# A four-layer attention chain on one core: the first layer of the next two items runs one turn ahead, inputs arrive transposed, two feed-forward weight pairs share a slot

## The chip, the cores and the metric

The kernel runs on one NeuronCore of a Trainium2 chip. The metric is the device time of one execution in microseconds (us), lower is better.

## What is computed

For each of 32 items the inputs are `x` and `ctx`, both 256 rows of 256 features, float32. Four layers follow each other:

- Layer 0 (the code's passes L0A and L0B, half of the heads each): cross attention with 16 heads of 64, queries from `x`, keys and values from `ctx`, masked by a per-item 256x256 mask; then output projection, residual with `x`, layer norm.
- Layer 1 (L1): attention with 16 heads of 16, keys and values from `ctx`, a per-item key mask; projection, residual, norm, a feed-forward of 1024 with ReLU, norm.
- Layer 2 (L2): the same attention with a QKV projection, projection, residual, norm.
- Layer 3: norm, self attention (SA) under a shared mask, norm, cross attention with `ctx` (CA), norm, a second feed-forward of 1024, residual.

```python
scores = jnp.einsum('bhqd,bhkd->bhqk', Q, K) / np.sqrt(DH)
attn   = softmax(where(mask, -inf, scores))
x      = layernorm(einsum('bhqk,bhkd->bqhd', attn, V) @ Wo + bo + x)
ff     = relu(x @ w1 + b1) @ w2 + b2
```

## The kernel before

All weights are loaded once and stay in SBUF (the on-chip memory). The 32 items are taken in 16 turns of a hardware loop, two items (two "streams", s = 0 and 1) in each. Every stream has its own buffers (`q_st`, `k_st`, `k_wide`, `inner`, `v_aug`, `x_t`, `y_t`, `ctx_t`), so both can be anywhere in the chain at once.

A turn is a list of 454 steps, each with a kind, a stream, a pass and a number. Threads of steps (per stream: the main line, the products that follow the scores, the key and value projections) are merged by the string `ORDER` (line 120), written out by hand or by a planner ahead of time. Every engine walks through the same list and runs its part of each step. An engine never goes back: when its part of a step has to wait on a semaphore, everything behind it in the list waits too. That is also true of the queue of SyncE (SP), which issues all DMAs.

The kinds, with their lines:

- `CT`, `XT` (684 to 689, 845 to 848): TensorE turns the loaded `ctx` and `x` (they arrive with tokens in partitions) so that features lie in partitions; ScalarE copies them out. The loads are lines 441 and 443.
- `K0`, `Q0`, `V0` (702 to 725): layer 0's projections, ScalarE writes the rounded part, VectorE (967) the remainder.
- `S0` (592): scores of two heads for all queries in one of the two big PSUM buffers `wide`; VectorE takes the maximum (1003), `P0` on ScalarE the exponential (826) and on VectorE the scaling (1013), `TP` turns the probabilities (700), `PV0` multiplies by values (624), `C0` copies out (839).
- `O`, `LNa`, `LNb`, `F1`, `F2`: output projection, the two halves of a layer norm (each with a turn on TensorE at line 570), feed-forward. Their matmuls are at line 562. A norm goes TensorE, VectorE, GpSimd (531), VectorE (1047), TensorE, ScalarE.
- `K`, `Q`, `V` of the later layers; SP restacks keys and queries by DMA (472 and 488) into `k_wide` and `q_st`.
- `X` (676): scores for the maximum alone, read by VectorE (987); `MT` turns the maxima; `E` (653): scores again, exponential on ScalarE (817, 814); `PV` (588), `C`, `N` (760, 994).
- `OUT` (789, 917): TensorE turns the result back, ScalarE adds a flag, SP stores it (500).

`X`, `E` and `S0` share the two `wide` buffers in the order of the list; everything else shares three small banks `misc` in turn. Step n may start only when the user of its buffer two units before (or three uses before) is done:

```python
pe.wait_ge(wide_free[w].sem, wide_free[w].at(i, e // 2))      # S0, line 599
b = u % BANKS                                                 # misc, line 632
```

In the list of before the turn begins with layer 0 of both items side by side (about the first 115 steps), then come L1, L2, SA, CA of both, and the last steps are the second feed-forward and `OUT`. Nothing of a turn's items is begun in the turn before, except that the loads are issued at the turn's start, once the results have been stored from `rows` (439).

## Time and profile before

| | us |
|---|---|
| median of 3 runs | 7696.01 (7695.13 to 7700.21) |
| the profiled execution | 7701.55 |
| its span, first to last instruction | 7699.8 |
| TensorE matmuls busy | 6402.8 (83%) |
| VectorE busy | 3466.2 (45%) |
| ScalarE busy | 3039.3 (39%) |
| mean granted TensorE clock | 0.901 of full speed |

The span starts with 44 us in which the weights are loaded; then come 16 turns of 478.6 us. "Busy" of TensorE (PE) is modelled from pipelined matmuls, and a matmul of float32 data shows as two records.

### The profile page before, as it was taken

Reading aid. Unit: us, or ns where it says so; the run is one execution under the profiler, and the core shown is the slowest. Engines: PE = TensorE matmul, PEld = TensorE weight load, DVE = VectorE, ACT = ScalarE, POOL = GpSimd, SP = SyncE. Lnnn points to the kernel's source line nnn. Section 1 sums busy time; section 2 is a strip of 40 time slices with the busy share of each in tenths; the row PEclk is TensorE's granted clock in tenths of the full one; section 3 lists DMA queues with packets and bytes.
Section 4 is the critical chain, followed back from the end, with each engine's and each line's share of the span. In section 5 each row is a group of like instructions: output and inputs, shape, how many; then the busy total and the mean of one; then the engine's idle time right before and its main releaser. Section 6 shows DMA issues by size and latency. Waiting matters only on the chain.

```text
span 7699.8 us, 111556 instructions
## 1 busy us (share of the span) xinstructions
PE 6402.8 (83%) x40388; PEld 4257.3 (55%) x40580; DVE 3466.2 (45%) x7273; ACT 3039.3 (39%) x6608; POOL 215.9 (3%) x491
## 2 busy tenths in 40 slices
PE   6888788888888888888888888888888888888888
PEld 4556465554655546555465554555555555555555
DVE  4434444344444444444444444544445444454443
ACT  3344443434434344343443433434334343343433
POOL 0000000000000000000000000000000000000000
PEclk9899898998989989898898989899898998989989
DMA  2311312122121221222212212122121211213112
GB/s 83 39 31 26 39 24 37 31 30 35 26 35 31 30 34 27 35 33 28 34 27 34 35 26 34 27 35 35 26 34 27 38 31 26 36 26 43 26 26 37
DMA packets 276991, 254.05 MB, mean 33 GB/s; under 512 B 41841, under 2 KB 275122, under 8 KB 276402
## 3 DMA queue, kind: packets, MB, share of 16 engines
q1 hardware_dynamic: 276402, 246.22, 22.1%
q8 instruction: 366, 6.00, 0.4%
q14 instruction: 223, 1.83, 0.1%
HBM read 31.12 MB, written 8.39 MB: 5 GB/s over the span
## 4 chain that ended last, share of the span: by engine, by line
PE 61%; DVE 12%; DMA 8%; issue 7%; ACT 6%; SPq 5%; POOL 2%; ACTq 0%; POOLq 0%; DVEq 0%
PE misc L562 24%; PE acc L588 7%; DMA q_st<-inner 5%; PE wide L653 4%; PE misc L570 4%; DVE neg_max L987 4%; SPq L488 4%; PE wide L676 3%; PE misc L700 3%; PE wide L608 3%; PE acc L624 3%; PE misc L724 2%; DVE probs L1013 2%; PE misc L760 2%; ACT probs L817 2%
## 5 line engine op out<-in xcount | busy, mean ns | idle before, releaser
L987 DVE TENSOR_REDUCE neg_max<-wide 128x4 f32<-128x1024 f32 x1024 | 1211.6, 1221 | 642.4 <-PE wide L676 641.2
L817 ACT ACTIVATE probs<-wide 128x1024 f32<-128x1024 f32 x768 | 775.5, 1025 | 774.1 <-PE wide L653 593.2
L676 PE MATMUL wide<-k_wide,q_st 63*128 63x256 f32 x4096 | 618.0, 401 | 312.8 <-DMA q_st<-inner 169.6
L676 PEld LDWEIGHTS wide<-k_wide,q_st 63*128 63x128 f32 x4096 | 397.6, 246 | 678.8 <-DVE neg_max L987 215.8
L588 PE MATMUL acc<-probs,v_aug 128*32 128x256 f32 x8192 | 691.1, 437 | 19.2 <-ACT probs L817 11.7
L653 PE MATMUL wide<-q_st,k_wide 64*128 64x256 f32 x4096 | 540.0, 358 | 42.1 <-DVE neg_max L987 31.8
L653 PEld LDWEIGHTS wide<-q_st,k_wide 64*128 64x128 f32 x4096 | 351.0, 216 | 352.1 <-issue 238.6
L570 PE MATMUL misc<-ident,rows 128*128 128x128 f32 x1536 | 264.8, 299 | 300.9 <-DVE rows L1047 174.2
L826 ACT ACTIVATE probs<-wide,top 128x256 f32<-128x256 f32 x1024 | 470.6, 478 | 46.9 <-DVE top L1003 46.9
L902 ACT ACTIVATE x_t<-misc,cols 128x256 f32<-128x256 f32 x384 | 196.5, 565 | 637.6 <-PE misc L570 637.2
L1003 DVE TENSOR_REDUCE top<-wide 128x2 f32<-128x512 f32 x512 | 329.2, 685 | 230.2 <-PE wide L608 229.9
L570 PEld LDWEIGHTS misc<-ident,rows 128*128 128x128 f32 x1536 | 181.9, 149 | 396.1 <-issue 241.9
L700 PE MATMUL misc<-ident,probs 128*128 128x128 f32 x2048 | 301.1, 289 | 105.2 <-DVE probs L1013 94.9
L884 ACT COPY v_aug<-misc 128x512 f32<-128x512 f32 x128 | 75.0, 586 | 773.5 <-PE misc L750 657.5
L994 DVE RECIPROCAL recip<-misc 128x8 f32<-128x8 f32 x512 | 103.4, 202 | 572.5 <-PE misc L760 572.5
L814 ACT ACTIVATE probs<-wide,pen_col 128x1024 f32<-128x1024 f32 x256 | 281.7, 1113 | 178.2 <-PE wide L653 100.3
L1047 DVE TENSOR_SCALAR rows<-misc,mean_var,rstd 128x256 f32<-128x256 f32 x448 | 222.8, 539 | 280.8 <-POOL rstd L531 280.8
L700 PEld LDWEIGHTS misc<-ident,probs 128*128 128x128 f32 x2048 | 231.0, 146 | 198.7 <-issue 108.6
L588 PEld LDWEIGHTS acc<-probs,v_aug 128*32 128x32 f32 x8192 | 196.7, 115 | 243.9 <-issue 95.4
L1032 DVE SCALAR_TENSOR_TENSOR y_t<-misc,cols,x_t 128x256 f32<-128x256 f32 x256 | 112.0, 479 | 471.2 <-PE misc L562 471.2
L760 PE MATMUL misc<-ident,summed 128*128 128x128 f32 x1024 | 234.5, 314 | 85.6 <-ACT summed L844 83.5
L872 ACT ACTIVATE inner<-misc,cols 128x256 fp32r<-128x256 f32 x384 | 160.8, 470 | 360.2 <-PE misc L562 360.2
(117 smaller groups left out, 10250.4 us busy)
## 6 DMA issues: line engine op xcount, KB each, us to landing
k_wide<-inner SPq DMA_DIRECT2D x768, 128.0 KB
q_st<-inner SPq DMA_DIRECT2D x768, 128.0 KB
rows<-in_ctx SPq DMA_DIRECT2D x32, 256.0 KB, 3.2
y_t<-in_x SPq DMA_DIRECT2D x32, 256.0 KB, 3.6
out<-rows SPq DMA_DIRECT2D x32, 256.0 KB, 2.2
q_st<-neg_max_rows SPq DMA_DIRECT2D x256, 16.0 KB
mask<-in_mask SPq DMA_DIRECT2D x33, 64.0 KB
k_wide<-few_rows SPq DMA_DIRECT2D x68, 8.0 KB
```

Of the source, the lines that this page charges most:

```text
L488: sp.dma_start(q_st[s][at:at + 16, :, :].bitcast(F32), split(s, part)[:, j, :].bitcast(F32)).then_inc(q_dma[s].sem, 16)
L562: ins = mm(misc[b][:, half_, :], w[:, k, m * P:m * P + P], x[:, k, :], start=k == 0, stop=k == n - 1)
L570: ins = turn(misc[b][:, j_, i_ * P:i_ * P + P], src[:, i_, j_ * P:j_ * P + P], ident[:, :])
L588: ins = mm(acc[r:r + SLOT, 0:S], v16(s)[:, kt, PAIRS * j + 2 * (n // QT) + pp, :], probs[w][:, j, pp, :], start=kt == 0, stop=kt == QT - 1 ...
L653: ins = mm(wide[w][:, j, pp, :], k_wide[s][rr, p, keys], q_st[s][rr, p, :], start=a != SA and pp == 0, stop=True, skip_group_check=True)
L676: ins = mm(wide[w][:, j, qt, :], q_st[s][rr, n, qt * P:qt * P + P], k_wide[s][rr, n, :], start=a != SA and qt == 0, stop=True, skip_group_ ...
L700: ins = turn(misc[b][:, kt, qt * P:qt * P + P], probs[w][:, j, qt, kt * P:kt * P + P], ident[:, :])
L760: ins = turn(misc[b][:, 0, qt * P:qt * P + P], summed[c][:, qt * P:qt * P + P], ident[:, :])
L817: ins = fn(probs[w][:, :, :, :], wide[w][:, :, :, :], ACT.Exp, scale=SCALE[a])
L826: ins = fn(probs[w][:, j, qt, :], wide[w][:, j, qt, :], ACT.Exp, bias=top[z % 2][:, j, qt:qt + 1], accum_out=total[z % 2][:, j, qt:qt + 1])
L987: v.tensor_reduce(neg_max[s][:, :, PAIRS + n::H].rearrange("p t j -> p j t"), wide[w][:, :, :, :], AX_X, ALU.max, negate=True).then_inc(wi ...
L1003: v.tensor_reduce(top[z % 2][:, j, :], wide[w][:, j, :, :], AX_X, ALU.max, negate=True).then_inc(top_ready[z % 2].sem, 1)
```

## The change

- Layer 0 gets a set of buffers that both streams share (`q0`, `k0`, `v0`, `context0`, `c0_t`, `mask0`, `pen0`), so item s = 1 goes through it after item s = 0. Its result goes to `y_n[s]`.
- The loop body has 458 steps: L1 to CA of this turn's items, and layer 0 of the next turn's two items, merged in by a new `ORDER`. `FIRST_ORDER` (98 steps) does layer 0 of the first two items alone ahead of the loop, which now runs 15 times; `LAST_ORDER` (359 steps) does the last two items' later layers alone behind it. All engines wait for `primed` between the three.
- The host hands in `x` and `ctx` transposed and turns the output back. `CT`, `XT` and the turn and eviction of `OUT` are gone; `OUT` is one addition on VectorE over 128x512. `ctx` is loaded twice per item (`c0_t`, `ctx_t`).
- `w1f, w1g` and `w5f, w5g` share `wf, wg`. SP reloads both (1 MB each) twice a turn: step `W6` once both streams' first feed-forward has been read, step `W1` once both streams' second has.
- `v16` holds heads 17 columns apart with the column of ones set once; small tiles are merged.

```diff
+def last_steps(s):
+    out = [("T", s, CA, 0), ("O", s, CA, 0)] + norm(s, 6) + feed(s, 6) + [("OUT", s, CA, 0)]
+    return out + ([("W1", s, 6, 0)] if s == STREAMS - 1 else [])
...
+AHEAD, LATER = threads()
+THREADS = LATER + AHEAD
...
 ORDER = (
+    "4064156040615516700000004001101201510220122222011022120042222112011333033331113031363373335067307760"
+    "1700107606701774610117177715700100170717066710777716770770171001770221122021221020202212616072222670"
...
+        q0, k0 = (sb(n, [P, PAIRS, S], F32R) for n in ("q0", "k0"))
+        v0 = sb("v0", [P, QT, H0, 64])
+        context0 = sb("context0", [P, FT, S])
+        c0_t = sb("c0_t", [P, KT, S])
+        x0_t = [sb(f"x0_t{s}", [P, KT, S]) for s in two]
...
+            def load_first(w, s):
+                s_, _, ago = half_before(s, L0A)
+                b = w.i * STREAMS + (w.turn * STREAMS + s)
+                wait_used(sp, w, w.seg.last_use["V0", s_, L0B, 0], ago=ago)
+                settle(sp)
+                sp.dma_start(c0_t[:, :, :], t["ctx_t"][bass.ds(b, 1)].rearrange("b (k p) s -> p (b k) s", p=P)
+                             ).then_inc(load_c0[s].sem, 16)
+                sp.wait_ge(pen0_ready.sem, pen0_ready.at(w, w.seg.pen0_no[s]))
...
+                    elif st.kind in ("W6", "W1"):
+                        for x in two:
+                            wait_used(sp, w, w.seg.last_use["F2", x, a, 0])
+                            settle(sp)
+                        to_f, to_g = ("w5f", "w5g") if st.kind == "W6" else ("w1f", "w1g")
+                        sp.dma_start(wf[:, :, :], t[to_f]).then_inc(ff_dma.sem, 16)
+                        sp.dma_start(wg[:, :, :], t[to_g]).then_inc(ff_dma.sem, 16)
...
-                    if kind == "CT":
-                        pe.wait_ge(load_ctx[s].sem, load_ctx[s].at(i, 16))
-                        ins = turn_square(b, rows[s])
-                    elif kind == "XT":
-                        pe.wait_ge(load_x[s].sem, load_x[s].at(i, 16))
-                        ins = turn_square(b, y_t[s])
...
+                            pe.wait_ge(ff_dma.sem, ff_dma.at(w, 0 if a == 1 else 16 * 2))
+                        ins = project(b, wf, x_t[s], (2 * n, 2 * n + 1))
...
+                    elif kind == "OUT":
+                        wait_result(dve, w, "F2", s, 6)
+                        v.tensor_tensor(y_t[s][:, :, :], y_t[s][:, :, :],
+                                        flag_row[:, :].unsqueeze(1).to_broadcast([P, KT, S]), ALU.add
+                                        ).then_inc(out_ready[s].sem, 1)
...
+                    if kind == "PEN0":
+                        wait_first_scores(dve, w, s, L0A)
+                        dve.wait_ge(load_m0[s].sem, load_m0[s].at(w, 16))
...
+            steps(When(FIRST, 0, 0))
+            pe.wait_ge(primed, 2)
+            with pe.Fori(0, TURNS - 1) as i:
+                steps(When(BODY, i, 1))
+            pe.wait_ge(primed, 3)
+            steps(When(LAST, 0, TURNS))
```

The new list around the places that the prediction speaks of (kind, stream, pass; SP, PE and the others all walk it in this order):

```
turn's start:  LDR0 LNa0 LD0 PEN1.0 LNa1 LDR1 PEN0.0 LNb0 K0.L1 Q0.L1 K0(layer 0) LNb1 PEN1.1 K1.L1 Q1.L1 Q0(layer 0) V0(layer 0) X0.L1 x7 V X0.L1 ...
into L2:       Q0.L2 F1 F1 TP F1 PV0 C0 P0 F1 V1.L2 TP X0.L2 X0.L2 F2 X0.L2 X0.L2 W6 PV0 X0.L2 ... V0 X0.L2 S0 S0 P0 LNb1 X0.L2 ...
into SA:       Q0.SA LNa1.3 O(layer 0) V0(layer 0) LNb1.3 LNa1.4 K0(layer 0) X0.SA ...
into CA:       Q0.CA PV V0.CA PV C E1 N E1 PV S0 P0 PV C X0.CA K1.CA TP X0.CA X0.CA PV0 S0 ...
turn's end:    F2 OUT1 F2 P0 W1 OUT0 TP PV0 C0 O(layer 0)
```

## Rows read from the trace of the kernel before

**Rows 1.** The page: TensorE's part of section 1, and granted clock in 40 slices.
```profile
PE 6402.8 (83%) x40388; PEld 4257.3 (55%) x40580; DVE 3466.2 (45%) x7273; ACT 3039.3 (39%) x6608; POOL 215.9 (3%) x491
...
PEclk9899898998989989898898989899898998989989
```
**Rows 2.** Busy time by stretch, one per turn: turn 2, and the sum of 16.
```profile
522.60:1001.20 478.60, 398.52 (x2524) 265.17 (x2536) 216.34 (x454) 189.95 (x413) 13.13 (x30) 0.90 0.22 32
...
sum 7657.90, PE 6402.18 PEld 4256.92 DVE 3462.77 ACT 3037.98 POOL 210.20; mean PE 400.14 PEld 266.06 DVE 216.42 ACT 189.87 POOL 13.14
```
**Rows 3.** The same view inside turn 4: PE, PEld, DVE, ACT, POOL busy, clock.
```profile
1488.00:1600.00 112.00, 103.18 (x636) 70.87 (x644) 63.66 (x160) 61.79 (x195) 0.00 (x0) 0.99 0.11 16
1600.00:1664.00 64.00, 49.38 (x318) 32.53 (x319) 31.14 (x52) 22.35 (x40) 2.02 (x6) 0.76 0.20 27
1664.00:1712.00 48.00, 46.12 (x273) 37.05 (x266) 16.29 (x46) 16.34 (x33) 2.78 (x6) 1.00 0.34 46
1712.00:1744.00 32.00, 21.00 (x119) 13.47 (x117) 18.35 (x23) 6.35 (x10) 0.93 (x2) 0.77 0.26 32
1744.00:1776.00 32.00, 27.47 (x248) 16.24 (x245) 14.35 (x40) 19.18 (x30) 1.85 (x4) 0.96 0.01 2
1776.00:1808.00 32.00, 23.67 (x89) 12.84 (x90) 16.16 (x24) 5.39 (x12) 1.85 (x4) 0.73 0.83 99
1808.00:1856.00 48.00, 46.21 (x346) 24.71 (x347) 16.95 (x34) 24.28 (x37) 0.93 (x2) 1.00 0.14 21
1856.00:1904.00 48.00, 35.19 (x205) 21.15 (x198) 25.13 (x36) 11.73 (x19) 0.93 (x2) 0.68 0.35 49
```
**Rows 4.** TensorE's waits in turn 2: us in total, times, longest.
```profile
PE misc L570 <- DVE rows L1047: 11.3, 7, 3.3
PE wide L676 <- DMA q_st<-inner: 11.0, 5, 3.8
PE wide L676 <- DVE neg_max L987: 7.6, 15, 1.1
PE misc L700 <- DVE probs L1013: 6.0, 8, 1.7
PE misc L760 <- ACT summed L844: 5.2, 7, 1.2
PE misc L570 <- DMA rows<-in_ctx: 5.0, 1, 5.0
PE wide L671 <- issue: 4.2, 2, 4.1
PE misc L570 <- DVE y_t L1032: 4.1, 5, 1.0
...
PE misc L570 <- DMA y_t<-in_x: 1.0, 1, 1.0
```
**Rows 5.** Timeline of PE in turn 2: turns of 128x128 back to back with projections.
```profile
731.40 0.60 PE L570 MATMUL misc<-ident,y_t 128*128 128x128 f32 x4
731.84 7.07 PE L562 MATMUL misc<-inner,w1g 128*128 128x256 f32 x32
```
**Rows 6.** Groups of instructions by line: VectorE's copy of 128x512.
```profile
L1021 DVE COPY probs_t<-misc 128x512 f32<-128x512 f32 x256 | 175.8, 687 | 123.2 <-PE misc L700 123.2
```
**Rows 7.** Busy time by stretch in turn 2: layer 0, then the later layers.
```profile
529.00:663.80 134.80, 121.51 (x726) 84.50 (x733) 71.28 (x181) 67.93 (x211) 0.92 (x2) 0.97 0.13 20
663.80:1001.40 337.60, 275.30 (x1793) 179.32 (x1796) 144.80 (x274) 120.15 (x200) 12.21 (x28) 0.88 0.25 33
```
**Rows 8.** Busy time by stretch while weights load; the last column is GB/s.
```profile
25.00:30.00 5.00, 0.00 (x0) 0.00 (x0) 0.00 (x0) 0.00 (x0) 0.00 (x0) 1.00 1.10 370
```
**Rows 9.** Timeline of one layer-0 unit in turn 3: scores, maximum, last of the exponentials.
```profile
1020.71 0.38 PE L601 MATMUL wide<-pen,ident_b 128*128 128x512 bf16 x1
...
1022.04 1.29 DVE L1003 TENSOR_REDUCE top<-wide 128x2 f32<-128x512 f32 x2 [3.03 <-PE wide L608]
...
1025.30 0.23 ACT L826 ACTIVATION_READ_ACCUMULATOR probs<-wide,top 128x1 f32 x1
```

More of the change, by code:

```diff
@@ L87, in prepare @@
     if a == L1:
-        out = [("O", s, a - 1, 0)] + norm(s, 0)
+        out = norm(s, 0)
     elif a == L2:
-        out = context_out + norm(s, 1) + feed(s, 1) + norm(s, 2)
+        out = context_out + norm(s, 1) + feed(s, 1)
+        out += [("W6", s, 1, 0)] if s == STREAMS - 1 else []
+        out += norm(s, 2)
     elif a == SA:
@@ L98, in prepare, with later_layers @@
     return out
[L101 to L108 removed]
+def last_steps(s):
+    out = [("T", s, CA, 0), ("O", s, CA, 0)] + norm(s, 6) + feed(s, 6) + [("OUT", s, CA, 0)]
+    return out + ([("W1", s, 6, 0)] if s == STREAMS - 1 else [])
+def later_layers(s):
+    main, after, keys = [], [], [("LDR", s, L1, 0), ("PEN1", s, L1, 0)]
     for a in (L1, L2, SA, CA):
@@ L129, in schedule @@
-def schedule():
-    left = [list(t) for t in THREADS]
-    assert [ORDER.count(str(k)) for k in range(len(left))] == [len(t) for t in left]
-    raw = [left[int(k)].pop(0) for k in ORDER]
-    steps, u, e, z, g, l = [], 0, 0, 0, 0, 0
-    for kind, s, a, n in raw:
-        steps.append(Step(kind, s, a, n, u, e, z, g, l))
-        u += USES.get(kind, 0)
-        e += kind in ("E", "S0", "X")
-        z += kind == "S0"
-        g += kind == "PV0" or (kind == "PV" and n % 2 == 0)
-        l += kind == "LNa"
-    return steps, u, e, z, g, l
@@ L154, with threads @@
-SUMMED_NO = {(t.s, t.a, t.n): no for no, t in enumerate(t for t in STEPS if t.kind == "C")}
-N_SUMMED = len(SUMMED_NO)
-LAST_USE = {(t.kind, t.s, t.a, t.n): t.u + USES[t.kind] - 1 for t in STEPS if t.kind in USES}
-KQ_NO = {}
-for st in STEPS:
-    if st.kind in ("K0", "Q0", "K", "Q"):
-        before = sum(2 if kind in ("K0", "Q0") else 1 for kind, s, a in KQ_NO if s == st.s)
-        KQ_NO[st.kind, st.s, st.a] = before + 1
+    return main + last_steps(s), after, keys
+def threads():
+    first = [first_layer(s) for s in range(STREAMS)]
+    later = [later_layers(s) for s in range(STREAMS)]
+    ahead = [sum((f[k] for f in first), []) for k in range(2)]
+    return ahead, [later[k % STREAMS][k // STREAMS] for k in range(3 * STREAMS)]
@@ L165 @@
+BODY = Segment(THREADS, ORDER)
+FIRST = Segment(AHEAD, FIRST_ORDER)
+LAST = Segment([t[:-1] if t[-1][0] == "W1" else t for t in LATER], LAST_ORDER)
+assert BODY.n_units % 2 == 0 and BODY.turned % 2 == 0
+When = namedtuple("When", "seg i turn")
 K_DMAS = {L1: 8, L2: 6, SA: 6, CA: 6}
@@ L400, in wait_results, with wait_used @@
+        def wait_used(eng, w, *made, ago=False):
+            if ago and w.seg is not BODY:
+                return
             for bank in range(BANKS):
@@ L627, in first_layer_values, with steps @@
                 ins.then_inc(turned_read[z % 2].sem, 1)
-            with pe.Fori(0, TURNS) as i:
-                for st in STEPS:
+            def steps(w):
+                for st in w.seg.steps:
                     s, a, n, u = st.s, st.a, st.n, st.u
@@ L913, in _ @@
                         ins.then_inc(misc_free[b].sem, 1)
-                    elif kind == "OUT":
-                        wait_misc_full(act, i, u)
-                        for tt in range(QT):
-                            ins = fn(rows[s][:, tt, :], misc[b][:, tt, :], ACT.Identity, bias=flag[:, 4 + tt:5 + tt])
-                        ins.then_inc(misc_free[b].sem, 1)
+            steps(When(FIRST, 0, 0))
+            act.wait_ge(primed, 2)
+            with act.Fori(0, TURNS - 1) as i:
+                steps(When(BODY, i, 1))
+            act.wait_ge(primed, 3)
+            steps(When(LAST, 0, TURNS))
         @block.vector
@@ L1058, in _ @@
                         ins.then_inc(misc_free[b].sem, 1)
+            steps(When(FIRST, 0, 0))
+            dve.wait_ge(primed, 2)
+            with dve.Fori(0, TURNS - 1) as i:
+                steps(When(BODY, i, 1))
+            dve.wait_ge(primed, 3)
+            steps(When(LAST, 0, TURNS))
 def shape_constants():
     ident = np.eye(P, dtype=np.float32)
-    return {"ident": ident, "fixed": np.ones((1, S), np.float32)}
+    return {"ident": ident}
 def head_columns(w):
```

808 lines of the change are left out of this document (438 added, 370 removed).

## The prediction

> **What bounds the kernel now.** I read the page first: TensorE is busy 83% of the span, VectorE 45%, ScalarE 39%, so TensorE sets the pace, and its granted clock is below full in most slices [rows 1]. Next the busy time turn by turn: 16 equal turns of 478.6 us, with 400.1 us of PE busy in each, so 78.5 us of a turn are idle on PE [rows 2]. The span is 44 us of weight loading plus 16 x 478.6.
>
> Then I cut one turn into stages [rows 3]. Layer 0 of both items (the 112 us of the first row) has PE busy 92% at clock 0.99. Four other stretches, of 64, 32, 32 and 48 us, are the opposite: PE busy 49.4, 21.0, 23.7 and 35.2 us at clocks 0.76, 0.77, 0.73 and 0.68. They are the entries into L1, L2, SA and CA, where norms, restacking DMAs and the maxima follow each other and the other stream stands at the same place. So layer 0 is dense and leads the turn, and the thin places come later, when nothing independent is left. The change moves dense work next to thin work.
>
> The waits of PE in one turn say what the thin places wait for [rows 4]: the middle of a norm (11.3 us in 7 waits), restacked queries (11.0, and 4.2 more filed under "issue", which is the first `X` of SA), the maxima on VectorE (7.6), layer 0's own chain from exponential to turn (6.0), sums copied out (5.2), the load of `ctx` and `x` at the turn's start (5.0 and 1.0), residual additions (4.1).
>
> **The clock.** Of a stretch at mean clock c, 2(1 - c) runs at 1.2 GHz and the rest at 2.4. For the four thin stretches this is 0.48, 0.46, 0.54 and 0.64 of them; with their busy times that makes 23.7 + 9.7 + 12.8 + 22.5 = 68.7 us of PE busy at half rate, which full rate would do in half. So 34 us of the 400 are inflation, and a turn has about 366 us of PE work at full clock. After the change it is 363: no turn can be shorter than that.
>
> **The change, part by part, per turn.**
>
> Turns removed: `CT`, `XT` and `OUT` are 6 groups of four 128x128 turns. From the start of such a group to the next instruction takes 0.44 us back to back [rows 5], so 2.6 us, and I take 3 with the stragglers. Their six ScalarE evictions lie beside other work. The addition for `OUT` on VectorE costs about 0.7 us per item by the nearest row of 128x512 [rows 6], between 0.6 and 1.3; VectorE is idle more than half of the turn, and nobody but the store waits, so zero.
>
> Waits covered. In the new list I look at what stands between the producer and the step that waited.
> - Restacked queries: behind `Q0.L1` now come `K0`, `Q0`, `V0` of layer 0 and L1's projections of stream 1, over 10 us of PE work (`K0` and `Q0` are 16 records each, half of the 7.07 us row [rows 5]); behind `Q0.L2` four `F1`, two `TP`, a `PV0`; behind `Q0.SA` an `O`, a `V0` and a `K0` of layer 0, 14 us. The longest wait was 4.1 us. I take 13 of 15.2.
> - The middle of the norms: the same pieces stand between `LNa` and `LNb` in most places, not at the turn's start. 8.5 of 11.3.
> - Loads at the turn's start: `LDR0` and `LD0` still come first in the turn, but PE has `O` of layer 0 (7.1 us by the row of 32 records [rows 5]) and two norms before it needs them. 5 of 6.
> - Layer 0's chain: later-layer units stand between. 5 of 6. Residual additions: 2.5 of 4.1.
> - The maxima and the rest (about 36 us in many small waits): L1 and SA keep their runs of `X` with nothing between. 3.
>
> Together 37. Ends: none of it (the waits go elsewhere), or all 78.5.
>
> Clock: once the long waits are gone, PE stays fed through the entries to L2, SA and CA, but not through L1's run of `X`, which was at about half clock and stays. I take half of the 34 us, 17; the ends are 0 and 34.
>
> The Trainium skill's page "TensorE: Matmul & The Clock Gate", in "HAM oscillation — how this bites in real kernels", says that pauses in PE's work bring the half clock back and that the work behind them pays. The low clock right where the long waits stand agrees. Read to its end, with no long pause left, it would give all 34 us instead of 17, 405 a turn.
>
> Weight swap: 2 MB twice a turn. While the weights load, the DMA engines move 370 GB/s [rows 8], so a swap lasts 5.7 us. `W6` stands more than 10 us of PE work ahead of `Q1.L2`, whose restacking is behind it in SP's queue; `W1` has `TP`, `PV0`, `O` of layer 0 on PE behind it, 9 us. The second feed-forward needs its weights two passes later. I take zero; fully exposed it is 11.4. VectorE waits at the turn's start for `PEN1`'s load behind `W1` and the norm behind it is held, but the same 9 us cover that. If the cover were gone the norm would come up to 5.7 us late.
>
> A turn becomes 478.6 - 3 - 37 - 17 = 421.6 us.
>
> **Fill and drain.** The pieces outside the loop cost more than the one turn that they replace. `FIRST`: layer 0 took 134.8 us for two items side by side [rows 7]. One after the other on shared buffers has a longer chain per unit but lacks L1's projections: between 111 us (what that stretch would be without any PE idle and without the L1 steps in it) and 195 (16 units fully in series); I take 140, nearest to the row. `LAST`: the later layers took 337.6 [rows 7]; with L1's projections and a cold start 350, between 330 and 365. The two handovers, where all engines drain, 5, between 2 and 15. Start of the first item stays at 44 (2 MB less to load, more constants to set).
>
> **Sum.** 44 + 140 + 350 + 5 + 15 x 421.6 = 6863 us of span. The profiled execution was 1.75 us above its span, and the median 5.5 us below that execution: 6860 for the median.
>
> **Rivals.**
>
> *Half cover.* The planned list fills the places where PE waits longest, but the new work has its own chains through the same VectorE, ScalarE, `misc` banks and `wide` buffers, and some waits only move. For it: VectorE has 25.1 us of work in the 48 us stretch into CA and 18.4 of 32 into L2 [rows 3], and each `S0` adds 1.3 us of maximum there [rows 9]. Against: it idles over half of the turn. With 20 of 37 recovered and 8 of 17: 447.6 a turn, 539 + 6714 = 7253, 7250 for the median.
>
> *Swaps exposed.* What stands behind 2 MB in SP's queue comes late, at both swaps: +11.4, 433 a turn, 7030. Against it is the cover counted above. The page "DMA: Bandwidth & Descriptors", "Queues, rings and completion order", of the Trainium skill says that each DMA engine consumes its ring in order. Small restacking transfers would then stand behind the whole swap. No row here shows a small transfer behind a large one.
>
> *Deeper than forecast.* The long waits all go and the clock stays full outside L1: 395 a turn, 6460.
>
> *Slower: layer 0 holds `wide`.* A unit of layer 0 keeps its buffer from its mask matmul at 1020.7 to its last exponential at 1025.5, 4.8 us [rows 9]. In the new list such units stand between `X`s and `E`s, and since PE never goes past a step, the second unit behind an `S0` stops all three strands until `P0` is done. If the whole hold of all 16 units is paid, it is 77 us a turn: 498, 8010 us. It decides from 3.5 us per unit on, where (7696 - 539)/15 = 477 a turn is reached. Against: before, `S0`s stood two in a row in the same two buffers and PE was busy 92% [rows 3], since `TP`, `PV0` and projections fill the hold; the new list puts them there too.
>
> *No effect* would need PE to be bound by work alone, and 78.5 idle us in each turn speak against that.
>
> **Chances.** Forecast 0.58, half cover 0.20, swaps exposed 0.10, deeper 0.07, slower 0.05. The range reaches down to 6600, where the clock returns fully (405 a turn), and up to 7280, half cover with a worse `FIRST`; outside are the slower case, most of the deeper one and a little of half cover. Below 0.2%, about 15 us, a measurement here can't tell a difference; only a chance of 0.01 lies there.
>
> **What would show it.** In the changed profile: 15 stretches of about 420 us; PE idle per turn near 40 instead of 78.5; mean clock from 0.90 to 0.94 or more; no wait of PE on `q_st<-inner` over 2 us in L2, SA, CA; no PE wait behind the wf, wg reload; VectorE and ScalarE busy per turn about as before. The first part would be wrong if the PE waits stay near 75 us under new names (`wide` released by line 826's successor above all); the clock part if the mean stays at 0.90; the fixed part if `FIRST` and `LAST` together are far from 490.

## The result and the profile after

| | before | after |
|---|---|---|
| median, us | 7698.11 (4 runs, 7695.13 to 7706.86) | 7471.47 (4 runs, 7469.08 to 7482.82) |
| ratio, 95% interval | | 0.9707 (0.969 to 0.9723) |
| span of the profiled execution, us | 7699.8 | 7467.3 |
| mean granted clock | 0.901 | 0.914 |

The change gains 227 us, 2.9%. I had forecast 838 us and a range that ended at 7280: the sign was right, the size wrong by far. The page of after, the lines that answer to [rows 1]:

```profile
PE 6277.0 (84%) x40198; PEld 4187.5 (56%) x40198; DVE 3471.8 (46%) x7306; ACT 2961.1 (40%) x6465; POOL 215.8 (3%) x464
...
PEclk9898998989989899898989989899898998989978
```

TensorE's (PE's) busy time fell by 126 us of 6403 and its share of the span hardly moved. The fall is in truth larger: the trace of before lacks 192 matmul records, 12 a turn (x40388 matmuls against x40580 weight loads [rows 1]), all of them mask matmuls of `S0` and `X`. Two such records in a row take 0.59 us at the higher clock where one takes 0.38, so each is worth 0.2 us there and some 0.4 at the lower clock. By that estimate a turn of before has 2.5 to 5 us more of busy time, and so much less idle time, than its rows say. The trace of after has all its records. Busy time by stretch (the columns of [rows 2]): the first segment (layer 0 alone), one body, the last segment:

```profile
42.30:228.00 185.70, 138.76 (x704) 93.03 (x704) 67.47 (x166) 64.94 (x201) 0.00 (x0) 0.83 0.03 7
...
1143.80:1601.70 457.90, 389.79 (x2517) 261.09 (x2516) 216.74 (x456) 185.10 (x404) 12.94 (x28) 0.92 0.27 43
7097.00:7467.30 370.30, 290.45 (x1818) 189.90 (x1816) 151.14 (x292) 122.17 (x204) 12.94 (x28) 0.83 0.30 44
```

The span is 42.3 + 185.7 + 15 x 457.9 + 370.3. A body takes 457.9 us where I had 421.6, which is 15 x 36.3 = 545 us of the miss; the segments outside take 598 instead of 539, the other 59. In a body PE is idle 68.1 us (forecast 41.5, before 78.5) and busy 389.8 (forecast 380, before 400.1), both of before as the rows give them. PE's waits in that body, which answer to [rows 4] (us in total, times, longest):

```profile
PE misc L687 <- DVE rows L1170: 7.9, 5, 5.0
PE misc L864 <- DVE neg_max L1102: 7.3, 5, 2.3
PE misc L810 <- DVE probs L1128: 6.2, 6, 2.3
PE wide L792 <- DVE neg_max L1102: 6.1, 7, 2.4
PE acc L740 <- DVE probs_t L1136: 4.9, 5, 1.5
PE wide L792 <- DMA q_st<-inner: 4.3, 3, 1.9
...
PE misc L869 <- ACT summed L961: 3.1, 5, 1.4
...
PE wide L769 <- DMA q_st<-row_tile: 2.4, 1, 2.4
```

The long waits on transfers did shrink: those on restacked queries from 15.2 to 4.3 us, and the two on loads are gone. But layer 0's chain (L810, L740) did not shrink, the wait of `MT` for the last maximum (L864) doubled, and `E` got a new one on the turned maxima (`row_tile`). The end of a body shows how such a wait comes about (timeline: start, length, instruction, in brackets the idle time before it):

```profile
1572.07 14.08 PE L679 MATMUL misc<-inner,wg 128*128 128x256 f32 x64
...
1586.19 0.88 DVE L1150 SCALAR_TENSOR_TENSOR y_t<-misc,cols,y_t 128x256 f32<-128x256 f32 x2 [5.30 <-PE misc L679]
...
1587.18 1.14 DVE L1128 TENSOR_SCALAR probs<-probs,share 128x256 f32<-128x256 f32 x4
...
1588.47 1.94 PE L810 MATMUL misc<-ident,probs 128*128 128x128 f32 x8 [2.32 <-DVE probs L1128]
...
1591.38 1.97 PE L740 MATMUL acc<-probs_t,v 128*64 128x256 f32 x8 [0.97 <-DVE probs_t L1136]
...
1593.92 9.52 PE L679 MATMUL misc<-context,w0o 128*128 128x256 f32 x32 [0.57 <-ACT context L956]
...
1609.99 1.12 PE L687 MATMUL misc<-ident,rows 128*128 128x128 f32 x4 [4.87 <-DVE rows L1170]
```

The list has `F2`, `OUT`, `F2`, `P0`. ScalarE's exponentials for that `P0` ended at 1574.5, but its scaling on VectorE (L1128, with a short reciprocal at 1587.0) stands in the list behind the eviction of the second `F2`, which PE finishes at 1586. So the scaling starts 12.5 us later than it could, and the whole chain behind it (`TP`, `PV0`, `O`, the norm that opens the next body) is bare, with part of `O` at the lower of the clock's two levels: 9.52 us where 32 such records take 7.07 [rows 5].

### The profile page after: what moved, and what is told of

Its sections match the earlier page's. It is cut to its first block, busy times and chain, and to the rows that moved or that the text cites. A ratio compares the mean times of both kernels' runs of the same rounds, so it can differ in the third digit from the quotient of the medians.

```text
span 7467.3 us, 110451 instructions
## 1 busy us (share of the span) xinstructions
PE 6277.0 (84%) x40198; PEld 4187.5 (56%) x40198; DVE 3471.8 (46%) x7306; ACT 2961.1 (40%) x6465; POOL 215.8 (3%) x464
## 4 chain that ended last, share of the span: by engine, by line
PE 59%; DVE 15%; ACT 8%; issue 7%; DMA 4%; SPq 2%; POOL 2%; DVEq 0%; POOLq 0%; ACTq 0%
PE misc L679 27%; DVE neg_max L1102 6%; PE acc L705 5%; PE wide L769 4%; DMA q_st<-inner 3%; PE misc L687 3%; PE wide L792 3%; PE acc L740 2%; PE wide L724 2%; PE misc L810 2%; PE misc L833 2%; SPq L580 2%; ACT probs L933 2%; ACT probs L930 2%; PE misc L859 2%
## 5 line engine op out<-in xcount | busy, mean ns | idle before, releaser
L705 PE MATMUL acc<-probs,v 128*32 128x256 f32 x8192 | 683.2, 423 | 60.2 <-ACT probs L933 28.3
L679 PE MATMUL misc<-x_t,wf 128*128 128x256 f32 x2048 | 480.9, 384 | 21.2 <-ACT x_t L1011 16.7
L679 PE MATMUL misc<-inner,wg 128*128 128x256 f32 x2048 | 453.1, 381 | 1.2 <-issue 1.0
L810 PE MATMUL misc<-ident,probs 128*128 128x128 f32 x2048 | 336.1, 314 | 132.0 <-DVE probs L1128 122.2
L679 PEld LDWEIGHTS misc<-x_t,wf 128*128 128x128 f32 x2048 | 376.5, 190 | 91.8 <-ACT x_t L1011 23.8
L679 PEld LDWEIGHTS misc<-inner,wg 128*128 128x128 f32 x2048 | 386.5, 190 | 61.2 <-DVE inner L1179 6.2
L949 ACT COPY probs_t<-misc 128x512 f32<-128x512 f32 x256 | 149.7, 585 | 646.7 <-PE misc L810 646.5
L740 PE MATMUL acc<-probs_t,v 128*64 128x256 f32 x2048 | 322.4, 442 | 90.9 <-DVE probs_t L1136 79.1
L810 PEld LDWEIGHTS misc<-ident,probs 128*128 128x128 f32 x2048 | 268.3, 160 | 188.8 <-issue 124.4
L1096 DVE SCALAR_TENSOR_TENSOR inner<-misc,cols,inner 128x256 fp32r<-128x256 f32 x384 | 168.0, 479 | 408.5 <-ACT inner L981 408.4
L1170 DVE TENSOR_SCALAR rows<-misc,mean_var,small 128x256 f32<-128x256 f32 x448 | 223.0, 540 | 278.6 <-POOL small L631 278.6
L705 PEld LDWEIGHTS acc<-probs,v 128*32 128x32 f32 x8192 | 184.2, 113 | 296.3 <-issue 99.4
```

The costliest lines, as they stand in the source:

```text
L679: ins = mm(misc[b][:, half_, :], w[:, k, m * P:m * P + P], x[:, k, :], start=k == 0, stop=k == n - 1)
L705: ins = mm(acc[r:r + SLOT, 0:S], v16[s][:, kt, h:h + SLOT], probs[d][:, j, pp, :], start=kt == 0, stop=kt == QT - 1, skip_group_check=True)
L740: ins = mm(acc[64 * j:64 * j + 64, 0:S], v0[:, kt, 2 * n + j, :], probs_t[z % 2][:, j, kt, :], start=kt == 0, stop=kt == QT - 1, skip_grou ...
L810: ins = turn(misc[b][:, kt, qt * P:qt * P + P], probs[d][:, j, qt, kt * P:kt * P + P], ident[:, :])
L1170: ins = v.tensor_scalar(rows[s][:, tt, :], misc[b][:, tt, :], mean_var[s][:, tt, 0:1], rstd[s][:, tt:tt + 1], ALU.subtract, ALU.mult)
```

## The experiments

Theories: **A**, the missing gain is in waits between engines that never go past a step; layer 0 on one set of buffers is one strand, and the merged list makes its steps and those of the later layers wait for each other. **B**, the weight swaps. **C**, the clock by itself. **D**, formed after the first new list: restacking DMAs pile up. **E**, formed last: the loop's edge. All medians, ratios to the kernel before with 95% intervals:

| run | us | ratio | clock |
|---|---|---|---|
| no_swap | 7458.08 | 0.9685 (0.9669 to 0.9701) | 0.916 |
| p0_early | 7373.35 | 0.9573 (0.9557 to 0.9589) | 0.921 |
| transposed_only | 7623.09 | 0.9909 (0.9892 to 0.9927) | 0.904 |
| apart (2 runs) | 8884.85 | 1.1533 (1.1504 to 1.1562) | 0.836 |
| warm_waits | 7504.56 | 0.9740 (0.9724 to 0.9757) | 0.934 |
| new_list | 7476.57 | 0.9711 (0.9684 to 0.9739) | 0.922 |
| new_list_mt | 7405.35 | 0.9624 (0.9608 to 0.9640) | 0.932 |
| list2 | 7568.11 | 0.9829 (0.9813 to 0.9845) | 0.914 |
| before_list | 7822.95 | 1.0174 (1.0148 to 1.0201) | 0.902 |
| k_early | 7363.98 | 0.9572 (0.9556 to 0.9588) | 0.928 |
| k_early2 | 7383.57 | 0.9597 (0.9581 to 0.9613) | 0.925 |
| three_bodies | 7366.43 | 0.9566 (0.9553 to 0.9579) | 0.922 |

**no_swap.**

```diff
-sp.dma_start(wf[:, :, :], t[to_f]).then_inc(ff_dma.sem, 16)
-sp.dma_start(wg[:, :, :], t[to_g]).then_inc(ff_dma.sem, 16)
+sp.dma_start(wf[:, 0:1, 0:256], t[to_f][:, 0:1, 0:256]).then_inc(ff_dma.sem, 16)
+sp.dma_start(wg[:, 0:1, :], t[to_g][:, 0:1, :]).then_inc(ff_dma.sem, 16)
```

> The changed kernel, but W6 and W1 move only small pieces (one row block of wf and wg) in place of 2 MB each; the second feed-forward then uses mostly the first one's weights. Theory A (the expected gain went into waits between the engines: layer 0 on shared buffers is one strand, and its steps wait on each other inside the new list): the swaps are hidden, 7460 to 7480 us. Theory B (the weight swaps delay what stands behind them in SP's queue and at the turn's end): up to 5.7 us of each of the two swaps per turn come back, 7300 to 7390 us. Theory C (the half-rate clock): no change either.

13 us less than the changed kernel, with spreads that don't touch. (The second feed-forward here uses mostly the first one's weights, so the result is not the kernel's.) All but 13 us of the swaps are covered, as predicted; B falls.

**p0_early.** One step of 458 moved, the end of `ORDER`: `P0` ahead of both `F2`.

```diff
-    "1723706307331733101331333063371010107706111171771107107777"
+    "1723706307331733101331333063371010107706111171777110107777"
```

> The changed kernel with one step of the loop body moved three places: the last P0 of a turn stands ahead of both F2 instead of behind them, so VectorE no longer has to evict the second F2 (at 1586.2 us in the trace) before it scales the probabilities that TensorE waits for. Theory A: the 2.3 us wait of TP at the turn's end goes, 15 times, and a little clock with it: 7400 to 7440 us. Theory B and C: nothing there but the swap or the clock counts, 7460 to 7480 us.

98 us less than the changed kernel, 1.3%, from one step, and more than the 32 to 72 us that A had expected of it. The same place in its timeline:

```profile
1126.16 1.04 PE L810 MATMUL misc<-ident,probs 128*128 128x128 f32 x8
...
1128.83 1.08 PE L740 MATMUL acc<-probs_t,v 128*64 128x256 f32 x8 [1.63 <-DVE probs_t L1136]
...
1130.49 7.17 PE L679 MATMUL misc<-context,w0o 128*128 128x256 f32 x32 [0.57 <-ACT context L956]
...
1144.43 1.11 PE L687 MATMUL misc<-ident,rows 128*128 128x128 f32 x4 [3.16 <-DVE rows L1170]
```

`TP` no longer waits, and `O` runs at full clock: 2.35 us back on work that nobody touched. A period went from 457.9 to 452.0 us. So the order holds at least that much of the missing gain. Most of it comes as clock: of the waits in this place `TP`'s 2.3 us and 1.7 of the norm's are gone, but TensorE now stands 2.5 us for nothing shown in front of the norm's first half (in the changed kernel VectorE stood there, 2.1), while `TP`, `PV0` and `O` run 4.1 us shorter.

**transposed_only.** The kernel before with `CT`, `XT` and the turn of `OUT` taken out (inputs and output transposed by the host); the addition for `OUT` adds zeros in place of the flag. The rest is the kernel before.

```diff
-                    if kind == "CT":
-                        pe.wait_ge(load_ctx[s].sem, load_ctx[s].at(i, 16))
-                        ins = turn_square(b, rows[s])
-                    elif kind == "XT":
...
+                    elif kind == "OUT":
+                        wait_result(dve, i, "F2", s, 6)
+                        v.tensor_tensor(y_t[s][:, :, :], y_t[s][:, :, :],
```

> The kernel before with one part of the change alone: x and ctx come in transposed, CT, XT and OUT's turn and eviction are gone, the result is stored from y_t after an addition on VectorE (of zeros, the flag is left out); two items side by side, no work ahead, all weights resident. By the rows: 3 us of TensorE per turn, and at the turn's start the copies between load and K0 (some 3 us). 16 x 3 to 16 x 7: 7585 to 7650 us. If this part alone gives nearly all of the 227 us, the interleaving gave nothing (7470 to 7520 us); if it gives under 50 us, the interleaving gave the rest.

74 us below the kernel before, 4.6 a turn, a third of the whole gain, and 1% is clear of the noise here. Everything else of the change, interleaving included, is worth 152.

**apart.** The body's order is that of the last segment and then that of the first: nothing is merged.

```diff
-    "4064156040615516700000004001101201510220122222011022120042222112011333033331113031363373335067307760"
...
-    "1723706307331733101331333063371010107706111171771107107777"
+    "1454054010155400000000011111001122210120022202221210323301322213233301140333140133333051010100100510"
...
+    "2220221221032330123221132331033331130333301101001010111001116666766767777777766777767677776776776776"
+    "6776677767767777777677767776777767677776767777777677777777"
```

> The changed kernel with its loop body in another order: first all later-layer steps of this turn's two items (in the order that the last segment has), then all steps of layer 0 for the next two items (in the order that the first segment has). Nothing of layer 0 is merged into the later layers any more; work, buffers and loads stay. It asks what layer 0 on one set of buffers costs by itself, and so what the merging earns. Theory A (on shared buffers layer 0 is a single strand with a long chain per unit, and most of what merging earns only pays for that): the body costs about what the two outer segments show, 185.7 + 370.3 = 556 us, a little less without the cold clock and the first loads, 535 to 556; 15 of them with 598 outside give 8620 to 8940. Rival (the 185.7 us of the first segment are an effect of the start: cold clock, first loads; warm, layer 0 costs the 140 that I had predicted, near the 134.8 of two items side by side): 140 + 345 = 485 a body, 7870.

8885, as A says. Busy time by stretch in its first body, the later layers and then layer 0:

```profile
228.00:589.00 361.00, 284.23 (x1808) 185.82 (x1808) 150.28 (x290) 121.62 (x204) 12.94 (x28) 0.85 0.31 45
589.00:781.80 192.80, 137.38 (x716) 92.02 (x716) 68.28 (x168) 64.33 (x202) 0.00 (x0) 0.83 0.07 22
```

Layer 0 by itself on shared buffers takes 192.8 us, so it is in the main not a matter of the start; side by side in the kernel before it took 134.8 [rows 7]. In part the rival, an effect of loads, is right: 11.0 of the 192.8 us are a wait for the load of `c_t`, 164.7 in 15 bodies. In the first body SP issues it at 590.2, right behind the 2 MB reload of `W1` (589.0), and it is there at 597.5. So where nothing covers a swap, what stands behind it is late, as "swaps exposed" has it. Most of the rest of PE's waits there are for layer 0's own chain: 29.0 us on the scaling (L810) and 12.2 on the turned probabilities (L740).

Now the gain can be written down per turn: 478.6 - 4.6 (turns) = 474.0; shared buffers, unmerged, 553.8, that is +79.8; merging takes off 95.9; 457.9 is left. Not all of the 79.8 is the price of the second set of buffers that was given up. Layer 0 accounts for 58.0 of it, 47.0 without the load; the rest is what lies outside layer 0, where the later layers take 361.0 us alone and took 337.6 before. So about half of what merging earns (47 to 58 of 95.9) pays for the single strand. Of the 95.9 about a third is clock: PE is busy 421.6 us in the body of apart and 389.8 in the merged one, with the same instructions. All of this is bookkeeping with one order for each structure.

**warm_waits.**

```diff
+for _ in range(3):
+    mm(flat(b), ident_b[:, :], ident_b[:, :].unsqueeze(1).to_broadcast([P, 4, P]), start=True, stop=True)
 wait_made(w, u, "LNa", s, a)
```

and the same ahead of `MT`'s wait.

> The changed kernel with three extra matmuls of 512 columns (identity times identity, into the misc bank that the step has just acquired and overwrites) before TensorE's wait for the middle of each norm and for the last maximum (LNb and MT, 22 places a turn; these two waits are 7.9 + 7.3 us of a turn). The extra work is an estimated 10 to 14 us of TensorE a turn. It asks whether the clock is a cause by itself. Theory C (the half-rate stretches are what ate the gain; feeding TensorE through the waits brings the clock back): mean clock well over 0.92, 0.94 or more, the kernel's own matmuls 8 us or more a turn shorter, which pays for the extra work: 7420 to 7480. Theory A (waits of an in-order list on dependencies; the clock follows them but is a small part): about half of the extra work lies in waits that are there anyway, clock up by 0.01 at most, +5 to +9 us a turn: 7550 to 7610.

33 us more than the changed kernel, between the theories. Its groups of extra matmuls (count, busy, mean ns) and PE's line of the page:

```profile
L892 PE MATMUL misc<-ident_b 128*128 128x512 bf16 x672 | 184.8, 384 | 2.3 <-DVE rows L1174 2.2
...
L863 PE MATMUL misc<-ident_b 128*128 128x512 bf16 x384 | 129.0, 453 | 0.0
```

```profile
PE 6422.7 (86%) x41254; PEld 4223.2 (56%) x41254; DVE 3471.4 (46%) x7306; ACT 2969.4 (40%) x6465; POOL 215.8 (3%) x464
```

Without the extra 313.8 us PE's own work took 6108.9 us, against 6277.0: 168 us shorter with the same instructions, at clock 0.934. So the half rate costs at least 168 us, 10 a turn. This filler didn't buy it: it cost 314 and found only 109 us of idle time to lie in. The Trainium skill's page "TensorE: Matmul & The Clock Gate" ("HAM oscillation — how this bites in real kernels") puts the lower clock behind pauses in PE's work; these 168 us agree.

**new_list.** The same 458 steps in another order, made by many small moves; the first of its five lines:

```diff
-    "4064156040615516700000004001101201510220122222011022120042222112011333033331113031363373335067307760"
+    "4450406015465601001006070101011100521210202212200212222004121221332310133330313011363337366703507774"
```

> The changed kernel with another order of the same 458 steps in its loop body, nothing else: the order of the first and last segments, the buffers, the loads and every instruction stay. The new order was made from the changed kernel's with the one moved step of the earlier run, by many small moves that bring a step ahead of one that would hold its engine, each kept where TensorE's waits as the trace shows them came out shorter. Examples: the second norm of the turn's start stands behind L1's first X; V and K projections stand between neighbouring X and E; the exponential and turn of layer 0 stand ahead of the second stream's feed-forward at the turn's end; MT has a V projection or a PV ahead of it. Theory A (the missing gain is in the order, that is in waits of engines that never go past a step): since one moved step gave 6 us a turn, 10 to 25 us a turn with no piece of work changed, the mean clock up with it to 0.925 or more: 7090 to 7320. Rival (the single strand of layer 0 and its two shared PSUM buffers bound the turn whatever the order; the one moved step was the only bad place): within 3 us a turn of that run: 7330 to 7420.

7477: no better than the changed kernel and 103 us above p0_early, outside of both. `MT`'s waits had gone from 117 to 31 us over the run as meant, but others came. SP's queue in one body (start, length, DMAs issued), and the step that waited for them:

```profile
1860.09 3.79 SPq L565 DMA_DIRECT2D k_wide<-inner  x6
1864.01 3.81 SPq L580 DMA_DIRECT2D q_st<-inner  x6
1867.93 1.38 SPq L586 DMA_DIRECT2D q_st<-row_tile  x2
```

```profile
1875.34 1.03 PE L763 MATMUL wide<-pen_t,ident_b 128*128 128x512 bf16 x2 [4.30 <-DMA q_st<-row_tile]
```

Two transfers of 16 KB end 7.4 us after the first was issued, because twelve restacks of 128 KB are ahead of them. 12 x 1.1 us and 2 us to the end give the 15.2 us from 1860.1: an estimate from this one place, and theory D. What the same pair takes with the queue empty shows in the changed kernel, at the first `E` of L1:

```profile
1185.85 1.38 SPq L586 DMA_DIRECT2D q_st<-row_tile  x2
...
1188.99 0.79 PE L769 MATMUL wide<-q_st,k_wide 64*128 64x256 f32 x4 [2.41 <-DMA q_st<-row_tile]
```

That is 3.1 us, so some 4.3 of the 7.4 are the transfers ahead.

**new_list_mt.** In new_list, `MT` of stream 0 in SA ahead of `Q1.SA`.

```diff
-    "0331130331330317730330113333031014171460000106010501607501110202201222211011202122020122212303403310"
+    "0331130331330317730330113333031014171460000106010500167501110202201222211011202122020122212303403310"
```

> The kernel of the run new_list with one step moved: MT of stream 0 in SA stands ahead of Q1.SA instead of behind it, so SP issues its two small DMAs (16 KB each, the turned maxima into q_st) ahead of Q1's six restacking DMAs of 128 KB, and behind only K1's six. In new_list SP issues K1's six in 3.8 us, Q1's six in 3.8, then the two small ones at 1867.93, and the first E of SA starts at 1875.34 after a wait of 4.30 us on them. Theory D (restacking DMAs pile up: each costs the queue about 1.1 us, and a small transfer behind twelve of them waits for all of them): from the first issue at 1860.1, 12 x 1.1 us and 2 us to the end give 1875.3, as seen; with six ahead it is about 1869, before TensorE is ready, so the wait of 4.3 us is gone, less about 1 us for a wait of MT for the last maximum: 3 us a turn, 7400 to 7450. Rival (the wait is only the late issue in SP's list, 3.8 us of issuing, and TensorE loses the same time to MT's wait instead): within 1 us a turn: 7460 to 7490.

71 us less, 1%, as D has it. In its trace the small pair stands between the restacks and `E` doesn't wait:

```profile
1845.00 3.79 SPq L565 DMA_DIRECT2D k_wide<-inner  x6
1848.90 1.37 SPq L586 DMA_DIRECT2D q_st<-row_tile  x2
1850.40 3.84 SPq L580 DMA_DIRECT2D q_st<-inner  x6
```

```profile
1857.65 0.59 PE L763 MATMUL wide<-pen_t,ident_b 128*128 128x512 bf16 x2
```

The wait that went is worth 4.3 us a turn and `MT` gives 2.1 of it back; 71 us in 15 turns are 4.7, so the rest came elsewhere, and the clock rose from 0.922 to 0.932. On TensorE the two steps could be swapped at that price (`MT` now waits 2.1 us for its maximum); on SP's queue they could not. The Trainium skill, page "DMA: Bandwidth & Descriptors", "Queues, rings and completion order", says that each DMA engine consumes its ring in order; this pair agrees. The prediction had used that rule for the swaps alone.

**list2 and before_list.** Orders made again with D's cost in the judgement, one for the changed kernel from p0_early's order, one for the kernel before from its own. Again their first lines:

```diff
-    "4064156040615516700000004001101201510220122222011022120042222112011333033331113031363373335067307760"
+    "4606450456016510000100700014012002202121052200221212110142222112313313303311033303167133056630373770"
```

```diff
-    "0000020111230212221210325203203231222021322340333231213320232212320233231203212232312333323303103330"
+    "0000012020311215222121032223013232220123402233332033212302322120322210231232231323333213323303103330"
```

> The changed kernel with its loop body's 458 steps in another order, nothing else. It starts from the order with the one moved step (7373 us) and was improved by small moves like the first new list, but judged with what that one showed: restacking DMAs pile up at about 1.15 us each, and a later transfer waits for all of them. Theory A with D (order sets the waits, and the queue of restacks is one of the things that the order must know): 3 to 8 us a turn below the run with the one moved step: 7250 to 7330. Rival (that run is at the floor of what an order can give on these shared buffers): 7350 to 7400.

> The control for it: the kernel before, with its own ORDER string (454 steps) put in another order by the same kind of moves, the same judging and the same number of tries; no buffer, load or instruction is changed. If the order before was as far from good as the changed kernel's, then what a better order gives is no property of the change. Theory A1 (the merged list of seven strands was the less well ordered one: one moved step gave it 98 us): the kernel before gains at most 3 us a turn: 7640 to 7700. Rival A2 (both lists are equally far from good, the two structures would keep their distance of 3 to 4%): 5 to 7 us a turn, 7580 to 7620.

Both got worse: 195 us above p0_early and 123 above the kernel before. Every expectation of these two falls. PE's longest waits over the whole run of list2:

```profile
PE misc L810 <- DVE probs L1128: 150.3, 88, 4.0
PE misc L687 <- DVE rows L1170: 132.3, 67, 6.6
PE acc L705 <- ACT probs L933: 114.8, 137, 1.7
```

`PV` (L705) now stands close behind its own `E`, and its wait on the exponential, 28.3 us in the changed kernel, is 114.8. In before_list the same kind of wait went from 11.7 to 57.4. So my judgement of an order was still too coarse, and theory A's claim that a better order is there to be had is shown only by hand-placed single steps. What the control does show: the seven merged orders of the changed kernel's 458 steps that I ran (apart left out) span 7364 to 7568, 2.8%, and two of the kernel before 1.6%. That is about as much as the change itself.

**k_early and k_early2.** At the start of p0_early's body: `K.L1` ahead of `LNb`; then layer 0's `K0` too.

```diff
-    "4064156040615516700000004001101201510220122222011022120042222112011333033331113031363373335067307760"
+    "4064156400615516700000004001101201510220122222011022120042222112011333033331113031363373335067307760"
```

and, for k_early2, `"40641564600155167000..."`.

> The kernel with the one moved step (P0 of layer 0 ahead of both F2, 7373 us) with one more: at the turn's start K.L1 of stream 0 stands ahead of LNb of stream 0 instead of behind it. K.L1 needs only ctx, which has landed by then; LNb waits for VectorE's norm. In the trace of that run TensorE waits 3.16 us before LNb (1144.43) and K.L1 behind it takes 0.9 us. Theory A (an in-order engine: what stands behind a waiting step without needing it is lost time): 0.9 us a turn plus what an earlier restack of K brings to the first X of L1, and so 10 to 25 us: 7350 to 7363. Rival (the turn's start is set by the norm's chain through VectorE and GpSimd, and the 0.9 us come back as a wait at Q.L1): 7368 to 7378.

> As k_early, and layer 0's K0 of stream 0 (16 matmul records, 3.6 us of TensorE at full clock) stands ahead of LNb too. Together 4.5 us of independent work then cover the wait of 3.16 us, but Q.L1, its restack and so the first X of L1 come later: between Q.L1 and that X there are then about 9.5 us of work instead of 13, and the restacks of K and Q of stream 0 take 16 DMAs at about 1.1 us each. Theory A alone: 3 us a turn below the run with the one moved step, 7315 to 7335. Theory D (the queue of restacks sets the first X, and the cover behind Q.L1 is needed there): the gain is lost in a wait on q_st of 2 us or more: 7350 to 7400.

7364 and 7384. The first is 9 us below p0_early, at the edge of what A expected (7350 to 7363), but the spreads touch (7362.18 to 7366.65 against 7364.11 to 7379.94): same or a trace better. The second has lost it again and 10 us more, and not through the restacks. Its `K0` covers little. Timeline of its body's start:

```profile
1129.87 1.03 PE L843 MATMUL misc<-ctx_t,w1k 128*128 128x256 f32 x4
1133.17 1.99 PE L679 MATMUL misc<-c_t,w0k 128*128 128x256 f32 x8 [2.28 <-DVE rows L1170]
1137.00 1.99 PE L679 MATMUL misc<-c_t,w0k 128*128 128x256 f32 x8 [1.83 <-DVE rows L1170]
```

`K0` needs nothing of the norm, and still waits for it: both `LNa` hold a bank of `misc` until VectorE has written the rows (L1170), `K.L1` took the third, and banks are handed out in the order of the list. Independent work is no cover when its buffer stands behind the wait.

But the 20 us between the two are not lost here. Over five bodies the way from `O` of layer 0 to L1's first `X` takes 34.4 us on average in k_early and 33.8 in k_early2; from that `X` to the second `Q` of L2 it is 128.9 against 130.6. In the body above, `K` of L2 runs at the lower clock (3.78 us for its 8 records, 1.99 in k_early). The pages, both with all 40198 matmul records, say the same of the whole run, and of what moving steps bought: PE is busy 6277.0 us and idle 1190.3 in the changed kernel, 6168.1 and 1192.3 in k_early, 6204.1 and 1174.8 in k_early2. So k_early's whole gain of 107 us is busy time, the same instructions run shorter, and k_early2 has less idle time and still loses. What set the clock in these stretches is not shown.

**three_bodies.** k_early with three bodies in each pass of the hardware loop.

```diff
-            with pe.Fori(0, TURNS - 1) as i:
-                steps(When(BODY, i, 1))
+            with pe.Fori(0, (TURNS - 1) // 3) as i:
+                for k in range(3):
+                    steps(When(BODY, i * 3, 1 + k))
```

and the same for the other engines.

> The kernel k_early (7364 us) with three bodies in each pass of the hardware loop, so 5 passes instead of 15; steps, their order and all waits stay. It measures the loop's edge. In the profile of k_early TensorE stands 2.53 us before the first norm of a turn with nothing waited for (14 such stands, one for each edge), and in that of the changed kernel VectorE stands 2.2 us in the same way (30.9 us in 14). Theory E (an edge of the loop costs the engine that is on the path 2 us or more, which the kernel before hid behind its wait for the loads and the merged one no longer hides): 10 of 14 edges go, 20 to 30 us less and a little of clock: 7325 to 7345. Rival (the stand is another wait that the trace does not show, such as a norm's chain): no change, 7358 to 7370.

7366: no change. Yet the edge is real. Stands for nothing shown, in front of the turn's first norm: VectorE's in the changed kernel (14 edges), TensorE's in k_early (14), VectorE's here (4; lines here are 2 to 4 higher in number); and the norm behind a start of a body without an edge, and with one:

```profile
  issue: 30.9, 14
```

```profile
PE misc L687 <- issue: 37.7, 14, 2.8
```

```profile
DVE stats L1165 <- issue: 10.9, 4, 3.3
```

```profile
1137.02 0.66 PE L689 MATMUL misc<-ident,rows 128*128 128x128 f32 x4 [1.72 <-DVE rows L1174]
...
1593.22 1.12 PE L689 MATMUL misc<-ident,rows 128*128 128x128 f32 x4 [4.61 <-DVE rows L1174]
```

The stands went with their edges and `LNb` waits 2.9 us less where there is none, 10 of 14 times. That it didn't show in the total has its likely counterpart in the clock: 0.921 to 0.924 in the five runs here, 0.927 to 0.928 in the four of k_early; in two stretches of 50 us, in L2 and in CA, k_early had 0.90 where this kernel has 0.83:

```profile
1268.41:1318.41 50.00, 38.76 (x298) 22.29 (x294) 32.03 (x56) 22.84 (x55) 0.93 (x2) 0.90 0.21 60
...
1468.41:1518.41 50.00, 42.59 (x308) 25.47 (x306) 22.85 (x44) 26.39 (x58) 0.00 (x0) 0.90 0.01 3
```

```profile
1272.30:1322.30 50.00, 38.17 (x271) 21.67 (x272) 28.96 (x52) 22.83 (x56) 0.93 (x2) 0.83 0.20 47
...
1472.30:1522.30 50.00, 41.85 (x286) 24.41 (x288) 22.77 (x44) 24.72 (x52) 0.00 (x0) 0.83 0.08 10
```

E is right about the stand and wrong about the total. Why the clock fell there stays open. (This profile has 39917 of 40198 matmul records, so its busy times are not set against k_early's.)

Five versions that do all the work beat both kernels: k_early, three_bodies and p0_early, all about 4.3% below the kernel before and 1.3 to 1.4% below the change, then k_early2 (4.0%) and new_list_mt (3.8%). The first three can't be told apart with certainty.

## Why the prediction was wrong

**Right.** The sign; PE as the engine that sets the pace; the weight swaps at about nothing (13 us); the turns removed, if low (3 a turn forecast, 4.6 measured with the waits that went with them); and among the covered waits the transfers:

| waits of PE in a turn, us | before | forecast change | after, change |
|---|---|---|---|
| restacked queries | 15.2 | -13 | 4.3, -10.9 |
| loads | 6.0 | -5 | 0, -6.0 |
| residual additions | 4.1 | -2.5 | 0.6, -3.5 |
| middle of the norms | 11.3 | -8.5 | 8.9, -2.4 |
| layer 0's chain (`TP`, `PV0`) | 6.9 | -5 | 11.1, +4.2 |
| all the rest | 35.0 | -3 | 43.2, +8.2 |
| idle in all | 78.5 | -37 | 68.1, -10.4 |

(Before, `PV0` waited 13.7 us in 16 turns, which I had left among the rest. The 2.5 to 5 us of missing records count as idle in the column of before, so the real fall of the idle time is nearer to 5 to 8 us than to 10.4.)

Of the 36.3 us by which a body missed, 26.6 are idle time (68.1 against 41.5) and 9.8 busy time (389.8 against 380).

**Wrong, first: "Waits covered ... Together 37".** It was 10.4, at most. I counted the PE work that stands between a producer and the step that waits for it, for each old wait, and did not run the new list's own chains. Three things then failed. Layer 0's chain: "later-layer units stand between" is true on PE, but `P0`'s scaling stands on VectorE behind an `F2` eviction and `TP` behind that (p0_early: 98 us for this one place). The norms: 5.0 of their 8.9 us are the bare norm at the turn's start, and work beside a norm can need a bank of `misc` that the norm holds (1.0 us a turn here, L843 on L1170; 4.1 in the body of k_early2). "The maxima and the rest ... 3": `MT` went from 3.5 to 7.3 us a turn, and `E` got 2.4 on the turned maxima. My "half cover" rival named this mechanism, and gave it 0.20 and 7250; even it recovered 20 of 37 where 10 was true.

**Wrong, second: the single strand was not priced inside the body.** The change gives up layer 0 side by side, the densest stage of the turn (PE 92% busy [rows 3]), for one strand. I saw this only for `FIRST`, where I took 140 "nearest to the row" between 111 and 195; it was 185.7 (9.3 of it PE's wait for the first `c_t`), near the end "fully in series", and 192.8 inside apart's body. That was 46 us once. In the body it weighs more: merging earned 95.9 us a turn, and 79.8 had been spent, 47 to 58 of them on the single strand.

**Wrong, third: "Clock ... 17".** PE's busy time fell by 10.3 us a turn by the rows and by some 13 to 15 with the missing records, of which about 3 are work removed, so 7 to 12 are clock. I tied it to the waits, and warm_waits bears out that filling them raises it. But it doesn't go by their sum: k_early is idle as long as the changed kernel and its busy time is 109 us shorter. `LAST` took 370 instead of 350, with its clock at 0.83.

The "slower" rival (layer 0 holds `wide`) shows in neither order. In apart's layer 0 the waits on `wide` are 2.3 us of 192.8, and in the merged body they are led by `X` on maxima, 6.1 us, no more than before.

## What to carry to other kernels

When work is merged into the gaps of an in-order list, price it as a schedule: for every moved step walk each engine's queue, the DMA queue, and every ring of buffers in list order, since a step is late if any one of them is. A stage that runs two strands side by side and becomes one must be costed at its new length before the overlap is counted; run it once unmerged to get that number, and take out the waits for loads that only the unmerged list has. And try single steps at the places where a chain lies bare: one step moved gave 98 us here, while three whole lists rearranged by a rough model lost 103 to 195.

## What the runs showed that was not expected

- Small DMAs behind large ones: two of 16 KB took 7.4 us behind twelve of 128 KB and 3.1 us with nothing ahead, and one list position cost 71 us in all.
- At the edge of the hardware loop VectorE stands 2.2 us each time (30.9 in 14), in k_early TensorE 2.7 (37.7 in 14), and the norm on the path is late by it; yet taking ten of the 14 edges away left the total where it was.
- Filler on TensorE shortens its own work: 22 small groups a turn took 168 us off the kernel's unchanged matmuls, and cost 314.
- Orders of the same steps can differ in the clock and not in the idle time: the changed kernel and k_early are idle 1190 and 1192 us and are 107 us apart.
- Orders of the same steps differ by 2.8% with nothing else changed. A comparison of two structures, each with one order, is uncertain by about that much (an estimate from these seven), however tight its interval is.
